# Routing, shared feed-forward and combining of a pre-norm decoder layer: keys instead of masks, weights applied while combining, and other places for a few products and transposes

**Profile.** One profiled execution on the slowest core, in us unless ns is written; L12 is line 12 of the kernel. 1 busy time (PEld: TensorE's weight loads), 2 busy tenths in 40 slices (PEclk: granted clock), 3 DMA queues, 4 the chain that ended last, 5 costly groups with the idle time before them and its releaser, 6 DMA issues.

```text
span 609.0 us, 9584 instructions
## 1 busy us (share of the span) xinstructions
PE 527.9 (87%) x3398; PEld 400.8 (66%) x3398; DVE 245.3 (40%) x545; ACT 224.4 (37%) x531; POOL 236.1 (39%) x236
## 2 busy tenths in 40 slices
PE   2999999999999999979996898769999999999630
PEld 1878887888788888867555566556666566665420
DVE  5223421332133314466775878212222222222098
ACT  2533243324333332344775432004444444444200
POOL 2631031103110310014662244736777777777300
PEclk9999999999999999997999899789999999999855
DMA  8269821102100000000000100007999999997283
GB/s 277 85 239 413 263 88 36 36 1 69 34 0 0 0 0 1 1 1 0 1 2 29 42 1 0 1 26 212 293 289 285 282 289 278 269 283 249 89 337 100
DMA packets 34777, 74.58 MB, mean 122 GB/s; under 512 B 5035, under 2 KB 10389, under 8 KB 34485
## 3 DMA queue, kind: packets, MB, share of 16 engines
q1 hardware_dynamic: 28597, 62.04, 32.0%
q0 software_dynamic: 6144, 12.08, 6.9%
HBM read 59.93 MB, written 14.68 MB: 123 GB/s over the span
## 4 chain that ended last, share of the span: by engine, by line
PE 62%; DVE 11%; DMA 8%; POOL 7%; issue 6%; ACT 5%; SPq 0%; POOLq 0%; ACTq 0%; DVEq 0%
PE ps L1009 27%; PE ps L1258 7%; DMA xe<-h_rows,src_row 6%; PE ps L1274 5%; PE ps L1055 4%; DVE ysum L981 4%; PE ps L1042 3%; POOL y_rows L516 2%; PE ps L1285 2%; PE ps L1201 2%; PE ps L1128 2%; DVE aT_lo L772 2%; PE ps L1064 2%; POOL xe L510 2%; ACT aT_hi L561 2%
## 5 line engine op out<-in xcount | busy, mean ns | idle before, releaser
L407 POOL TENSOR_TENSOR w_lo<-w_raw,w_hi 128x1024 fp32r<-128x1024 f32 x16 | 38.1, 2388 | 173.2 <-ACT w_hi L549 173.2
L1258 PE MATMUL ps<-wgu_s,xeT 128*96 128x352 f32 x256 | 88.0, 466 | 0.0
L510 POOL DMA_INDIRECT xe<-h_rows,src_row x64 | 62.7, 979 | 32.3 <-issue 13.7
L954 DVE COPY xeT<-ps 128x192 f32<-128x192 f32 x64 | 22.9, 358 | 122.7 <-PE ps L1250 122.7
L516 POOL DMA_INDIRECT y_rows<-oe,dst_row x64 | 60.7, 949 | 25.8 <-issue 13.7
L1274 PE MATMUL ps<-wd_s,heT 96*96 96x256 f32 x256 | 65.8, 380 | 0.0
L1258 PEld LDWEIGHTS ps<-wgu_s,xeT 128*96 128x96 f32 x256 | 42.2, 166 | 24.2 <-issue 1.2
L1009 PE MATMUL ps<-w_hi,xT_hi 128*128 128x512 f32 x128 | 53.6, 419 | 0.0
L1009 PE MATMUL ps<-w_hi,xT_lo 128*128 128x512 f32 x128 | 50.2, 392 | 0.0
L1009 PE MATMUL ps<-w_lo,xT_hi 128*128 128x512 f32 x128 | 50.0, 391 | 0.0
L577 ACT ACTIVATE k_s<-ps 128x512 f32<-128x512 f32 x32 | 19.1, 598 | 70.8 <-PE ps L1009 70.8
(11 more groups left out here) (161 smaller groups left out, 1049.2 us busy)
## 6 DMA issues: line engine op xcount, KB each, us to landing
wgu_s<-in_wgu SPq DMA_DIRECT2D x64, 352.0 KB, 9.0
wd_s<-in_wd SPq DMA_DIRECT2D x64, 176.0 KB
y_rows<-zeros SPq DMA_DIRECT2D x16, 384.0 KB, 12.1
y_t<-y_rows SPq DMA_DIRECT2D x8, 768.0 KB, 5.8
w_raw<-in_wq SPq DMA_DIRECT2D x4, 512.0 KB, 6.0
w_raw<-in_wk SPq DMA_DIRECT2D x4, 512.0 KB, 3.9
w_raw<-in_wv SPq DMA_DIRECT2D x4, 512.0 KB, 4.9
w_raw<-in_wo SPq DMA_DIRECT2D x4, 512.0 KB, 3.6
```

What stands on the lines that cost most here:

```text
L407: pool.tensor_tensor(w_lo[:, part, :], w_raw[:, part, :], w_hi[:, part, :].bitcast(F32), ALU.subtract).then_inc(s["w_lo_ready"], 1)
L510: pool.indirect_dma_start(xe[:, e % RING, :], None, h_rows, bass.IndirectOffsetOnAxis(ap=src_row[:, e:e + 1], axis=0), bounds_check=row_bo ...
L1258: ins = pe.matmul(ps[0:CAP, e % 2, 0:2 * M], xeT[:, e % 2, k, :], wgu_s[:, e % RING, k * 2 * M:(k + 1) * 2 * M], start=(k == 0), stop=(k = ...
```

**Timings so far.**

| | before |
|---|---|
| median of 3 (lowest to highest) | 615.6 us (606.83 to 617.12) |
| profiled execution: its time, span | 610.72 us, 609.0 us |
| PE / DVE / ACT / POOL busy | 527.9 / 245.3 / 224.4 / 236.1 us |
| first shared product, first transpose of gathered tokens (chain) | 340.78 us, 408.75 us |
| last scatter issued, last DVE operation (timeline) | 572.03 us, 606.41 us |
| DMA moved | 74.58 MB |
| chain that ended last | PE 62%, DVE 11%, DMA 8%, POOL 7%, issue 6%, ACT 5% |

**Reference program.**

```python
x = x + linear_attention(layernorm(x), Wq, Wk, Wv, Wo, bo)      # 32 heads of 64, relu features, no softmax
x = x + softmax_attention(layernorm(x), ctx, ctx)               # 8 heads
x = x + ffn(layernorm(x), ...)

def ffn(x):                                     # T=1024 tokens, H=256, E=64 experts, K=6, CAPACITY C=96
    scores = softmax(x @ gate_weight.T)
    gidx = top_k(scores.reshape(T, 8, 8).max(-1), 3)            # 3 of 8 groups
    topk_w, topk_i = top_k(where(group chosen, scores, 0), 6)
    pos = position of each (token, k) pair among the pairs of its expert, in the order of the tokens
    slot = expert * C + minimum(pos, C - 1)
    buf = zeros((E * C, H)).at[slot].set(x[tok])                # overflow: the last writer of slot C-1 wins
    out = (silu(buf @ Wg.T) * (buf @ Wu.T)) @ Wd.T              # per expert, M=176
    y = sum_k(out[slot] * topk_w)
    shared = silu(x @ Sg.T) * (x @ Su.T) @ Sd.T                 # MS=352
    return y + shared
```

**Change tried.** Routing: the experts of a token are also sorted by number (`es`), the one-hot rows, their sums and the table's operands are bf16, and the position of a pair is read by a top-8 over a key that holds expert and position. The table holds the row within a tile and a code of tile and rank instead of pair number and weight; its operands are made by ScalarE (rows) and GpSimd (codes) and its products run in four parts. Gathers wait for the source rows alone, scatters for the destinations. The shared feed-forward is unrolled, its operand is read from `xnT` without the copy by GpSimd, its additions move from GpSimd to VectorE inside the experts, and PE has the table ahead of its last tiles.

Weights: the eviction of an expert's output is a plain copy. In the tail PE sums three of a token's six rows with diagonal weight matrices, next to the overflow product, and VectorE the other three with multiply-adds. The rows of a token lie 8 rows apart in the buffer instead of 6, and all eight tiles are loaded at once.

Attention: the last two output products of the linear attention come in units 3 and 4 of the cross attention, behind the transposes, instead of both in unit 3; the first scores come before it; the row transposes and their moves come in step 17 of the loop instead of behind it.

Of removed code the diff shows short pieces only; the rest is in the kernel above.

```diff
-YRING = 4
-Y_ROWS = T * TOPK
+YSTEP = 8
+PE_SUMS = 3
+Y_ROWS = T * YSTEP
+PAST = 1024
...
+        w_pair = sb("w_pair", [P, TILES, TOPK])
+        diag = sb("diag", [P, TILES * PE_SUMS, P])
+        sh_y = ctx_s
...
+        chosen_e = in_routing("chosen_e", [P, TILES, TOPK, E], BF16)
+        half_sum = in_routing("half_sum", [P, TILES, TOPK // 2, E], BF16)
+        by_rank = in_routing("by_rank", [P, TILES, TOPK, TOPK])
+        slot_k = in_routing("slot_k", [P, TILES, TOPK])
+        at_slot = in_routing("at_slot", [P, TILES * TOPK, CAP], BF16)
+        what = in_routing("what", [P, TILES * TOPK, 2, E], BF16)
+        routing_memory.close()
+        y_t = sb("y_t", [P, TILES, TOPK, D])
...
+        def y_of_tile(j):
+            return y_rows[j * P * YSTEP:(j + 1) * P * YSTEP, :].rearrange("(p k) n -> p (k n)", k=YSTEP)
...
-                sp.dma_start(y_t[j % YRING][:, :], y_rows[j * P * TOPK:(j + 1) * P * TOPK, :].rearrange(
-                    "(p k) n -> p (k n)", k=TOPK)).then_inc(y_loaded[j % YRING], 16)
-            for j in range(YRING):
+                sp.dma_start(y_t[:, j, :, :].rearrange("p k n -> p (k n)"), y_of_tile(j)[:, 0:TOPK * D]).then_inc(y_loaded[j], 16)
+            for j in range(TILES):
                 load_rows(j)
             for j in range(TILES):
                 sp.wait_ge(s["out_ready"], j + 1)
                 sp.dma_start(out[j * P:(j + 1) * P, :], x_s[:, j, :]).then_inc(s["out_stored"], 16)
-                if j + YRING < TILES:
-                    load_rows(j + YRING)
...
-            for b in range(B - 1):
+            for b in range(B - 2):
                 scaled_root(b)
             for u in range(UNITS):
-                if u == 4:
+                if u == 1:
+                    scaled_root(B - 2)
+                if u == 6:
...
+            def lay_codes(c):
+                n = slice(c * 2 * TOPK, (c + 1) * 2 * TOPK)
+                codes = pair_code[:, :, :].rearrange("p j (k a) -> p (j k) a", a=1)[:, n, :]
+                pool.tensor_tensor(what[:, n, 1, :], chosen_e[:, :, :, :].rearrange("p j k e -> p (j k) e")[:, n, :],
+                                   codes.broadcast_to([P, 2 * TOPK, E]), ALU.mult).then_inc(s["codes_laid"], 1)
+            for j in range(4):
+                multiply_shared(j)
             pool.wait_ge(s["chosen_ready"], 1)
...
+            lay_codes(0)
+            lay_codes(1)
+            multiply_shared(4)
+            lay_codes(2)
+            lay_codes(3)
+            multiply_shared(5)
...
-            pool.wait_ge(s["tab_read"], 1)
+            pool.wait_ge(s["src_ready"], 1)
             for e in range(RING):
                 gather(e)
+            pool.wait_ge(s["dst_ready"], 1)
...
-            move_transposed(range(TILES // 2 - 1), TILES // 2, xnT, XT3)
+                if t == UNITS + 1:
+                    move_transposed(range(TILES // 2 - 1), TILES // 2, xnT, XT3)
             root(8, range(TILES - TB, TILES))
...
+            def shared_parts(j):
+                act.wait_ge(s["sh_gu_made"], j + 1)
+                at_least(act, s["sh_mult"], min(j - 1, TILES - 2))
+                nc.scalar.activation(sh_s[:, j % 2, :], ps[:, 0, 0:MS], ACT.Silu)
+                nc.scalar.copy(sh_u[:, j % 2, :], ps[:, 1, 0:MS]).then_inc(s["sh_silu"], 1)
+            def lay_rows(c):
+                n = slice(c * 2 * TOPK, (c + 1) * 2 * TOPK)
+                nc.scalar.mul(what[:, n, 0, :], chosen_e[:, :, :, :].rearrange("p j k e -> p (j k) e")[:, n, :],
+                              row_in_tile[:, 0:1]).then_inc(s["rows_laid"], 1)
+            for j in range(4):
+                shared_parts(j)
+                if j > 0:
+                    move_hidden(j - 1)
+                if j > 1:
+                    move_shared(j - 2)
+            act.wait_ge(s["chosen_ready"], 1)
+            lay_rows(0)
+            lay_rows(1)
+            act.wait_ge(s["pos_made"], 1)
+            nc.scalar.copy(more[:, :, :].rearrange("p j e -> p (j e)"), ps[:, 6, :]).then_inc(s["more_ready"], 1)
+            shared_parts(4)
+            move_hidden(3)
+            lay_rows(2)
+            lay_rows(3)
+            move_shared(2)
+            shared_parts(5)
+            move_hidden(4)
+            move_shared(3)
+            for j in range(6, TILES):
+                shared_parts(j)
+                move_hidden(j - 1)
+                move_shared(j - 2)
+            move_hidden(TILES - 1)
+            move_shared(TILES - 2)
+            move_shared(TILES - 1)
...
-                nc.scalar.mul(oe[:, e % RING, :], ps[0:CAP, 4 + e % 2, 0:D], w_slot[:, e:e + 1]).then_inc(s["oe_moved"], 1)
-            act.wait_ge(s["tab_read"], 1)
...
-            link(nc.vector.tensor_copy(i8f[:, :, :], i8[:, :, :]))
+            link(nc.vector.tensor_copy(i8f[:, :, 0:TOPK], i8[:, :, 0:TOPK]))
+            for j in range(TILES):
+                ins = nc.vector.max(es[:, j, :], i8f[:, j, :])
+            link(ins)
             each = [P, TILES, TOPK, E]
...
+            nc.vector.tensor_tensor(chosen_e[:, :, :, :], iota_e[:, :].rearrange("p (a b n) -> p a b n", a=1, b=1).broadcast_to(each),
+                                    es[:, :, 0:TOPK].rearrange("p j (k a) -> p j k a", a=1).broadcast_to(each),
+                                    ALU.is_equal).then_inc(s["chosen_ready"], 1)
+            dve.wait_ge(s["chosen_ready"], 1)
+            h = TOPK // 2
+            link(nc.vector.tensor_tensor(half_sum[:, :, :, :], chosen_e[:, :, 0:h, :], chosen_e[:, :, h:TOPK, :], ALU.add))
+            link(nc.vector.tensor_tensor(mask_b[:, :, :], half_sum[:, :, 0, :], half_sum[:, :, 1, :], ALU.add))
+            nc.vector.tensor_tensor(mask_b[:, :, :], mask_b[:, :, :], half_sum[:, :, 2, :], ALU.add).then_inc(s["mask_ready"], 1)
+            dve.wait_ge(s["mask_ready"], 1)
+            keys = iota_key[:, :].rearrange("p (a n) -> p a n", a=1).broadcast_to(wide)
+            link(nc.vector.tensor_tensor(key[:, :, :], mask_b[:, :, :], keys, ALU.mult))
+            link(nc.vector.tensor_scalar(es_key[:, :, :], es[:, :, :], float(P), float(PAST), ALU.mult, ALU.add))
+            ranks = [P, TILES, TOPK, TOPK]
+            link(nc.vector.tensor_tensor(by_rank[:, :, :, :], es[:, :, 0:TOPK].rearrange("p j (k a) -> p j k a", a=1).broadcast_to(ranks),
+                                         i8f[:, :, 0:TOPK].rearrange("p j (a n) -> p j a n", a=1).broadcast_to(ranks), ALU.is_equal))
+            link(nc.vector.tensor_tensor(by_rank[:, :, :, :], by_rank[:, :, :, :],
+                                         v8[:, :, 0:TOPK].rearrange("p j (a n) -> p j a n", a=1).broadcast_to(ranks), ALU.mult))
+            link(nc.vector.tensor_reduce(w_pair[:, :, :], by_rank[:, :, :, :], AX.X, ALU.add))
+            link(nc.vector.tensor_tensor(w_te[:, :, :], tmp[:, :, :], mask_b[:, :, :], ALU.mult))
+            before = ps[:, 5, :].rearrange("p (j e) -> p j e", j=TILES)
             dve.wait_ge(s["pos_made"], 1)
...
+            link(nc.vector.scalar_tensor_tensor(out=key[:, :, :], in0=before, scalar=float(CAP - 1), in1=key[:, :, :],
+                                                op0=ALU.min, op1=ALU.add))
+            dve.wait_ge(s["more_ready"], 1)
+            link(nc.vector.scalar_tensor_tensor(out=seen[:, :, :], in0=before, scalar=float(CAP - 1), in1=more[:, :, :],
+                                                op0=ALU.is_ge, op1=ALU.min))
+            link(nc.vector.tensor_tensor(key[:, :, :], key[:, :, :], seen[:, :, :], ALU.add))
+            for j in range(TILES):
+                ins = nc.vector.max(key8[:, j, :], key[:, j, :])
+            link(ins)
+            link(nc.vector.tensor_tensor(slot_k[:, :, :], key8[:, :, 0:TOPK], es_key[:, :, 0:TOPK], ALU.subtract))
+            slots = [P, 2 * TOPK, CAP]
+            for c in range(TILES // 2):
+                n = slice(c * 2 * TOPK, (c + 1) * 2 * TOPK)
+                nc.vector.tensor_tensor(at_slot[:, n, :], iota_c[:, :].rearrange("p (a n) -> p a n", a=1).broadcast_to(slots),
+                                        slot_k[:, 2 * c:2 * c + 2, :].rearrange("p j (k a) -> p (j k) a", a=1).broadcast_to(slots),
+                                        ALU.is_equal).then_inc(s["at_ready"], 1)
+            nc.vector.scalar_tensor_tensor(out=w_over[:, :, :], in0=before, scalar=float(CAP - 1),
                                            in1=w_te[:, :, :], op0=ALU.is_ge, op1=ALU.mult).then_inc(s["over_ready"], 1)
+            tab_row, tab_code = ps[0:CAP, TAB, 0:E], ps[0:CAP, TAB, E:2 * E]
             dve.wait_ge(s["tab_made"], 1)
...
+            link(nc.vector.tensor_scalar(code_i[:, :], tab_code, 0.0, None, ALU.max))
+            link(nc.vector.tensor_scalar(tile_i[:, :], code_i[:, :], 3, None, ALU.arith_shift_right))
+            link(nc.vector.tensor_scalar(part_f[:, :], tab_row, -1.0, None, ALU.add))
+            link(nc.vector.scalar_tensor_tensor(out=src_f[:, :], in0=tile_i[:, :], scalar=float(P), in1=part_f[:, :],
```

(159 more changed lines are left out.)

269 lines of the change are left out of this document (92 added, 177 removed).

**Estimate beforehand.** The prediction took PE's shared work to end last before the experts, DMA to bound the experts, and the load to bound the tail. Sum: 615.6 - 21 - 1 - 11 - 3, about 580 us, between 571 and 592.

**After the run.** The kernel now needs 4.4% less time.

| | before | after |
|---|---|---|
| median (lowest to highest) | 613.66 us (606.83 to 617.12), 4 executions | 587.09 us (582.98 to 594.12), 4 executions |
| ratio to before, 95% interval | | 0.9555 (0.949 to 0.962) |
| profiled execution: its time, span | 610.72 us, 609.0 us | 582.98 us, 581.2 us |
| PE / DVE / ACT / POOL busy | 527.9 / 245.3 / 224.4 / 236.1 us | 526.3 / 234.5 / 221.3 / 223.3 us |
| chain that ended last | PE 62%, DVE 11%, DMA 8%, POOL 7%, issue 6% | PE 68%, DMA 11%, DVE 9%, ACT 5%, issue 4%, POOL 2% |

The change took 4.5% away. A ratio is taken over the executions of a kernel's faster state alone, so it is not the quotient of the two medians. Busy time hardly moved; the waits between the engines did. Four marks cut each span into stretches.

The account below looks back on a forecast made before the run.

Parts of the forecast that it names:

- four savings: Whole kernel: 21 us before the first token transposes, 1 us in experts, 11 us in tail, 3 us from attention and earlier transposes.
- the attention reordering saves about 3 us: Attention, ahead of routing: the reordering and earlier transposes were to save about 3 us.
- TensorE's shared work ends last; 21 us gone in the routing stretch: Routing: source rows near 370 us, PE's shared work through at 388; first token transpose at 388 instead of 408.75 us.
- experts as before, perhaps 1 us less: Experts: DMA share 0.97, same bytes and products, plain eviction costing the same; early gathers save perhaps 1 us.
- the tail ends with the load, 11 us gone: Tail: loading 6.3 MB at 337 GB/s takes 19 us from 575, ending near 598 instead of 609 us.
- The forecast's bound for TensorE: Tail: 32 products instead of 8; a pair of tiles at most 7.2 us, less once the clock rises.
- The rival: Experts: farther scatters or gathers before weights make an expert 3.4 us instead of 2.55, adding 54 us: 634 us; slower 0.02.

**Why the prediction was right in its range, and too high in what it promised.**

The forecast was 580 us (571 to 592); 587.09 us were measured. Direction and range held. It expected 36 us to go; 26.6 us went between the medians and 27.8 us between the two profiled spans. Three of its four savings were too large, and the range was wide enough to take that.

**Main cause of the outcome: the routing stretch, 15.6 of the 27.8 us.** From the logits to the first transposed tokens the old kernel took 71.2 us and the new one 55.6. Three parts of it are priced, each from one profiled execution per kernel.
- The table's 48 products stood in front of the first gather with 11.75 us in fp32. In bf16, put back in their old place, they took 2.85 us: 8.9 us less. In that kernel the stretch was 52.6 us. The clock was 0.91 over the fp32 products and 1.00 over the bf16 ones, so about 1 us of the 8.9 is the clock (an estimate: 11.75 x 0.91 is 10.7). No run changed the type alone.
- The additions of the shared feed-forward ran on GpSimd beside VectorE's wide operations, at 2.61 and 4.58 us each instead of 0.73, and held up the table. With them alone moved to VectorE inside the experts, the old kernel's stretch shrank by 5.8 us and its time by 1.0% (ratio 0.990, 0.983 to 0.997).
- The table's place in the middle of the shared products is worth nothing up to the first tokens: the stretch was 52.6 us with the table last, and 52.7 us in an execution with the table in the middle and only the tail different. With the table last the experts took 165.9 us against 162.7, but an execution with an early table had 165.8 too, so this gain is not shown.

The first two make 14.7 us of the 18.6 us by which the stretch shrank with the table last. There the table starts 9.3 us sooner after the logits and is 8.9 us shorter. What the shorter routing arithmetic and the dropped operand copies hold of the rest was not separated.

**The second cause: the tail, 7.4 us.** With all six rows of a token summed by VectorE and everything else as after, the tail took 37.7 us, as in the kernel before (37.0), and the ratio to before was 0.969 instead of 0.956. So the gain of the tail comes from TensorE taking half of the sums. Loading all eight tiles at once gained nothing while VectorE made all the sums.

**Step "the attention reordering saves about 3 us": wrong.** Alone it gave ratio 0.9997 (0.9952 to 1.0041), with the logits at 336.5 us instead of 336.4. The profiled kernel after does have them at 333.3 us, but that is the earliest of six profiled executions with the new order; the others have 336.5, 337.4, 337.5, 340.4 and 341.1 us, and two with the old order have 335.1 and 336.4. The 3.1 us that the profiled span gained here are luck. The six differ in the granted clock between 300 and 320 us (1.00, 0.98, 0.80, 0.80, 0.73, 0.71 in the same order), 1.00 in the first row and 0.80 in the second (busy time of PE, PEld, DVE, ACT, POOL; clock; DMA share; GB/s):

```profile
300.00:320.00 20.00, 17.03 (x151) 11.07 (x150) 15.33 (x29) 14.27 (x54) 14.02 (x14) 1.00 0.01 2
```

```profile
300.00:320.00 20.00, 18.84 (x142) 12.21 (x138) 12.70 (x22) 11.00 (x43) 10.20 (x10) 0.80 0.01 2
```

The spread between executions of one order, 8 us, is far more than the order changed.

**Step "TensorE's shared work ends last; 21 us gone in the routing stretch": right in kind, 5 us too large.** The sum had 44 us of work and 3 us of waits for TensorE ahead of the first tokens. In the kernel after TensorE began at 334.9 us and reached them 54 us later, busy for 49.2 us and standing for 4.8. The work took 5 us more because of the clock: the first products ran at half speed, 5.05 us instead of 2.37, and more went at a low clock behind the table. The waits took 2 us more because TensorE stood in front of the table for one-hot rows:

```profile
365.09 0.87 PE L1302 MATMUL ps<-what,at_slot 128*96 128x128 bf16 x12 [1.24 <-DVE at_slot L968]
367.10 0.96 PE L1302 MATMUL ps<-what,at_slot 128*96 128x128 bf16 x12 [1.13 <-DVE at_slot L968]
368.36 1.52 PE L1302 MATMUL ps<-what,at_slot 128*96 128x128 bf16 x12 [0.31 <-DVE at_slot L968]
```

These are 2.7 us of waits, and the two groups of products behind them ran 2.5 us longer than later ones of their kind (3.73 + 3.22 us against 1.89 + 2.53 us). With a shared output product and the next tile's transposes put ahead of the table the waits were 1.9 us, no group behind it was slow, and the stretch was 50.7 us. But the execution in which only the tail was different had waits of 2.9 us and a low clock that cost about 1 us, and a stretch of 52.7 us; what this low clock costs changes from execution to execution, and one profile of each order does not show that the better place removes it.

The forecast put the first tokens at 388 us and the profile has 388.9, but that is luck. Its two marks in the old kernel were each one piece late: it counted eight shared tiles from 340.78 us, where the second one begins (the first begins at 336.24), and took 408.75 us for the first tokens, which were transposed at 407.58. In the kernel after the eight tiles start 6 us sooner than the forecast had them, half of it from the lucky early logits, and TensorE then takes 7 us longer. The forecast also read the old kernel's waits wrongly: TensorE stood 6.3 us for GpSimd's products of the shared feed-forward and not for its copies, and the position counts stood behind TensorE's own work and not for the mask.

VectorE and GpSimd got in each other's way while the one-hot rows were made. The four parts took 2.31 us in the median, 8.4 us together; the last one, begun when GpSimd had been idle for 1.2 us, took 1.35 us, which would make 5.4 us for four. In two other executions the four took 5.9 us, with VectorE operations ahead of them stretched instead, and ended 35 us after the logits as here. The source rows were ready at 371 us, as forecast (near 370).

On the trn2 chip the Trainium skill states a rule for this in "SBUF — State Buffer", section "Who interferes with whom": a VectorE instruction with two inputs in SBUF takes the read interface that GpSimd reads through, and one of the two waits for the other. The traces agree: in the kernel before a GpSimd addition that takes 0.73 us elsewhere took 4.58 us beside a VectorE operation of 4.96 us, and with the additions gone the same VectorE operation took 7.82 us beside a GpSimd one of 5.33 us.

**Step "experts as before, perhaps 1 us less": right.** 164.4 us became 162.7, with the same DMA share of 0.97 and TensorE busy 78.8 of 80 us. Executions of the new kernel and its variants had 162.5 to 165.9 us, so the 1.7 us are not clear of noise. The plain eviction took 0.37 us on ScalarE where the weighted one took 0.47 (the forecast had them equal), and the stretch shows nothing of it.

**Step "the tail ends with the load, 11 us gone": the load was sized right, the end behind it was not.** Where TensorE's only product of a tile waits for the rows, the last ones landed 22.1 us after the last scatter; the forecast had 22. The forecast then allowed 4 us to the end. But TensorE needs 2.12 us per tile, against 1.9 us between landings, and spends 2.90 instead of 1.56 us on the first three sums, at the low clock. It ended at 577.8 us, 26 us after the last scatter, and the last addition and the store took 3.4 us more. The tail lasted 29.6 us instead of the 26 forecast. The forecast's bound for TensorE, at most 7.2 us for a pair of tiles at the low clock, was too low as well: a pair took 8.0 us at that clock and 4.2 us at the full one.

The rival, that scatters to rows further apart or gathers ahead of weights slow the experts, did not show: the experts took 162.7 us instead of 164.4, a scatter issue 951 ns instead of 949, a gather issue 982 instead of 979.

**What to carry to other kernels.**

Ahead of a stretch that is bound by memory, look for what each engine does last before it: 48 fp32 products in front of the first gather took 8.9 us more than their bf16 form, and eight small additions of no urgency on GpSimd cost 5.8 us. Work that nothing waits for belongs where its engine idles and where the engine that it interferes with is quiet. When a sum is moved to TensorE to relieve VectorE, price it at both clocks. And before a few microseconds are credited to a new order, look at how far the same mark moves between executions of one order.

**What the runs showed of the hardware that was not expected.**

The tail now depends on TensorE's clock, and the same work can get the full clock after 4 us or after 16. Four profiled executions have the sums on TensorE. In each it had stood for about 9 us, waiting for the rows, and then worked without a gap. In the kernel after and in the one with the table last it had the full clock after 3.5 and 3.9 us, and the tail lasted 29.6 and 30.0 us. In the kernels with the table one step later and with the table's products made three times it had half the clock for 15.8 and 16 us: a tile cost 4.0 us instead of 2.12, and both tails lasted 35.8 us. What decided it stays open. The two stretches of one of these executions (us; busy time of PE, PEld, DVE, ACT, POOL; clock; DMA share; GB/s):

```profile
562.30:578.10 15.80, 15.80 (x33) 9.37 (x33) 5.88 (x13) 0.00 (x0) 0.00 (x0) 0.51 0.89 344
578.10:586.60 8.50, 8.50 (x33) 5.36 (x32) 6.48 (x14) 0.00 (x0) 0.00 (x0) 1.00 0.18 62
```
